# Graph network, layer 1: the rows of one more tile per round come through one-row DMAs with byte offsets in registers

### Which function is being tuned?

```python
# layer 1
h = gelu(x @ W_pre + b_pre)                     # table1 in the kernel: 6250 x 96, float32
msg = h[src] * bases                            # 200000 edges, bases = edge_attr_96
aggr = segment_sum(msg, dst, num_segments=6250)
x1 = x + aggr
y = gelu(gelu(x1 @ W1 + b1) @ W2 + b2)
x = layernorm(x + x1 + y)
```

### What was edited?

Seven tiles of each group were fetched through `src_i` or, in the eighth, by TensorE. Now, in the last group (u = 4) of rounds 1 to 38, the tile before the last is no longer gathered by GpSimd. Its 128 rows come by 128 DMAs of one row (384 bytes) into a new buffer `single`: 70 are issued by SyncE, in five portions of 14 spread over the groups, and 58 by ScalarE, in parts of 15, 15, 15 and 13 behind its copies for groups 1 to 4. Each takes its byte offset from a register; ten registers are loaded at a time. The offsets of all rounds are made once in layer 0: two strided DMAs fetch the source numbers, ScalarE multiplies them by the bytes of a row and stores them in `row_at`. One load for each of the two engines brings a round's offsets. VectorE multiplies the tile by its attributes in an operation of its own, which waits for the row DMAs of both engines, and the rows of the next round wait for it. A second set of offsets, for `table0`, is made and stored too, but nothing reads it.

```diff
@@ -24,6 +24,7 @@
 INT32 = mybir.dt.int32
 INT16 = mybir.dt.int16
 BF16 = mybir.dt.bfloat16
+BYTE = mybir.dt.uint8
 ALU = mybir.AluOpType
 ACT = mybir.ActivationFunctionType
 AX = mybir.AxisListType
@@ -44,6 +45,8 @@
 PART = 7
 ROW3, ROW3_PITCH = 214, 216
 HOTS = 2
+AT_ONCE = 10
+BY_SYNC1 = 70
 
 
 def gnn(nc, x, src, dst, edge_attr, w0, att_src, att_dst, bias0, w_pre, b_pre, w1, b1, w2, b2, out):
@@ -99,6 +102,7 @@
 
         table0 = nc.dram_tensor("table0", (N, D2), FP32, kind="Internal").ap()
         table1 = nc.dram_tensor("table1", (N, D), FP32, kind="Internal").ap()
+        row_at = nc.dram_tensor("row_at", (ROUNDS, 2 * P), INT32, kind="Internal").ap()
 
 
         iota = sb("iota", [P, NP], mybir.dt.int16)
@@ -183,6 +187,11 @@
         run = sb("run", [1, GROUPS])
         win_tab = sb("win_tab", [1, 3, GROUPS + 1], INT32)
 
+        single = sb("single", [P, D])
+        sync_at = upto[:, 0:P].bitcast(INT32)
+        act_at = run[:, 0:P].bitcast(INT32)
+        made_at = rowt[0:ROUNDS, 0, 0:2 * P].bitcast(INT32)
+
         group_no = sb("group_no", [TG, 2], INT32)
         chunk_end = sb("chunk_end", [TG, MCHUNKS], INT32)
         begun = sb("begun", [TG, MCHUNKS, 2])
@@ -325,6 +334,12 @@
         e1_hot, e1_msg, x1_hot = sem("e1_hot"), sem("e1_msg"), sem("x1_hot")
         e1_fed = sem("e1_fed")
 
+        sync_row, act_row, single_free = s_w0, s_dsts, s_tab0
+        sync_at_in, act_at_in = s_x[0], s_x[len(parts) - 1]
+        sync_go, act_go = s_line, s_begun
+        FETCH_ROUNDS = ROUNDS - 1
+        SYNC_ROW1, ACT_ROW1, SINGLE1, SYNC_AT1, ACT_AT1 = 16 * 3, 16 * 6, 1, 16, 32
+
         p_top, p_topb, p_newp = bank[0][0:WIN, 0:P], bank[1][:, 0:WIN], bank[1][:, P:P + WIN]
         p_acc0, px_acc0 = bank[2][0:D1, 0:WIN], bank[2][0:D1, P:P + WIN]
         p_src, p_dst = bank[5][:, 0:TILES], bank[5][:, P:P + WIN]
@@ -472,6 +487,28 @@
 
             return t[bass.ds((it + ahead) * SLOTS * GE, SLOTS * GE)].rearrange("(u e) -> u e", e=GE)
 
+        def rowed(it, u):
+
+            return u == SLOTS - 1 and not first(it) and it is not ROUNDS
+
+        def row_bytes(eng, reg, table, n):
+
+            at = eng.snap(reg, True, min_val=0, max_val=(N - 1) * n * 4)
+            return table.rearrange("n d -> (n d)").bitcast(BYTE)[bass.ds(at, n * 4)].rearrange("(a b) -> a b", a=1)
+
+        def row_place(p, n):
+
+            return single[p:p + 1, 0:n].bitcast(BYTE)
+
+        def fetch_rows(eng, name, numbers, regs_at, table, n, first_row, landed):
+
+            for a in range(*regs_at, AT_ONCE):
+                b = min(a + AT_ONCE, regs_at[1])
+                regs = [eng.alloc_register(f"{name}{k}") for k in range(a, b)]
+                eng.load(regs, numbers[0:1, a:b])
+                for k, reg in enumerate(regs, a):
+                    eng.dma_start(row_place(first_row + k, n), row_bytes(eng, reg, table, n)).then_inc(landed, 16)
+
         def gathered(g, it):
 
             return 16 * (TILES * it + (LAST_T if g is LAST else TILES))
@@ -485,10 +522,12 @@
                 return 16 * (it + 1)
             return 32 * ROUNDS if it is ROUNDS else 32 * it + 16
 
+        assert BOOKED == SLOTS
+
         def gathered1(it, u):
 
-            if u >= BOOKED:
-                return 16 * TILES * (it + 1)
+            if u == SLOTS - 1:
+                return 16 * ((TILES - 2) * it + TILES)
             if it is ROUNDS:
                 return 16 * ((TILES - 1) * (ROUNDS - 1) + TILES + LAST_T)
             return 16 * ((TILES - 1) * it + TILES)
@@ -564,6 +603,14 @@
             sp.dma_start(src_last[0:LAST_E // LAST_T, :], src[LAST * GE:E].rearrange("(p j) -> p j", j=LAST_T))\
                 .then_inc(s_last, 16)
 
+            last_group = src[0:ROUNDS * SLOTS * GE].rearrange("(r e) -> r e", r=ROUNDS)[:, (SLOTS - 1) * GE:SLOTS * GE]
+            sp.dma_start(made_at[:, 0:P].rearrange("r (p j) -> r p j", j=1),
+                         last_group[:, 0:P * (TILES - 1)].rearrange("r (p j) -> r p j", j=TILES - 1)[:, :, TILES - 2:TILES - 1],
+                         allow_slow_non_contiguous=True).then_inc(s_last, 16)
+            sp.dma_start(made_at[:, P:2 * P].rearrange("r (p j) -> r p j", j=1),
+                         last_group.rearrange("r (p j) -> r p j", j=TILES)[:, :, TILES - 1:TILES],
+                         allow_slow_non_contiguous=True).then_inc(s_last, 16)
+
             def store_table():
 
                 with sp.Fori(0, CHUNKS - 1) as c:
@@ -644,9 +691,33 @@
                 if full < b:
                     sp.dma_start(h32[0:N - FULL * P, FULL, :], table1[FULL * P:N, :]).then_inc(landed, 16)
 
+            SHARE1 = -(-BY_SYNC1 // SLOTS)
+            PORTION1 = [(k * SHARE1, min((k + 1) * SHARE1, BY_SYNC1)) for k in range(SLOTS)]
+            AHEAD1 = 3
+
+            def fetch_rows1(it, portion, name):
+                if portion == 0:
+                    sp.wait_ge(sync_at_in, SYNC_AT1 + 16 * it)
+                    sp.sem_inc(sync_go, 1)
+                    sp.wait_ge(single_free, SINGLE1 + it - 1)
+                    sp.sem_inc(sync_go, 1)
+                fetch_rows(sp, f"row1_{name}_", sync_at, PORTION1[portion], table1, D, 0, sync_row)
+
+            def load_rows1(it, u):
+
+                if first(it):
+                    return
+                if u < AHEAD1 and not second(it):
+                    fetch_rows1(it - 1, SLOTS - AHEAD1 + u, it)
+                if u == AHEAD1 - 1:
+                    sp.dma_start(sync_at[:, 0:BY_SYNC1], row_at[bass.ds(it, 1), 0:BY_SYNC1]).then_inc(sync_at_in, 16)
+                if u >= AHEAD1:
+                    fetch_rows1(it, u - AHEAD1, it)
+
             def load1(it, k):
                 for u in range(SLOTS):
                     load_attr(it * SLOTS + u, it, u)
+                    load_rows1(it, u)
                     if u == 0 and not first(it):
                         load_booked_src(it)
                     if first(it) and u == SLOTS - 2:
@@ -664,12 +735,15 @@
                         load_table(c)
 
             store_table()
+            sp.wait_ge(act_at_in, 32)
             rounds(sp, load0, alone=2)
             load_last(e0)
             sp.wait_ge(e0.free, GROUPS + SLOTS)
             round_of(src_i, src, 0, 0, e1.src[0])
             round_of(dst_i, dst, 0, 0, e1.dst[0])
             rounds(sp, load1, alone=2)
+            for k in range(AHEAD1):
+                fetch_rows1(ROUNDS - 1, SLOTS - AHEAD1 + k, "last")
             sp.wait_ge(e1.free, LAST + 1)
             load_last(e1)
             sp.dma_start(attr[0:LAST_E // LAST_T, 0, 0:LAST_T * D],
@@ -700,7 +774,7 @@
 
             def gather_last(e, free, table, width):
 
-                pool.wait_ge(s_last, 16)
+                pool.wait_ge(s_last, 16 * 3)
                 pool.wait_ge(free, LAST + 1)
                 for j in range(LAST_T):
                     row_gather(rows[:, 0, j * width:(j + 1) * width], table, src_last[:, j:j + 1], e.rows[0])
@@ -735,7 +809,7 @@
                     if not first(it):
                         pool.wait_ge(e1.free, it * SLOTS + u + 1)
                         pool.sem_inc(g_go, 1)
-                    for j in range(TILES - booked(it, u)):
+                    for j in range(TILES - booked(it, u) - rowed(it, u)):
                         row_gather(rows[:, u, j * D:(j + 1) * D], table1, src_i[:, k, u, j:j + 1], e1.rows[u])
 
             rounds(pool, gather0, alone=2)
@@ -780,6 +854,12 @@
                 act.activation(zcol[:, u, :], bank[3 + u][:, :], ACT.Copy, scale=SLOPE).then_inc(a_colc, 1)
             act.sem_inc(a_tc, 1)
             every_chunk((1, turned), (0, columns0))
+
+            act.wait_ge(s_last, 16 * 3)
+            act.activation(made_at[:, 0:P], made_at[:, 0:P], ACT.Copy, scale=float(D * 4))
+            act.activation(made_at[:, P:2 * P], made_at[:, P:2 * P], ACT.Copy, scale=float(D2 * 4)).then_inc(s_const, 1)
+            act.wait_ge(s_const, 6)
+            act.dma_start(row_at, made_at).then_inc(act_at_in, 16)
 
             act_lo = [act.alloc_register(f"window{u}") for u in range(SLOTS)]
 
@@ -901,6 +981,7 @@
             act.sem_inc(f_st, 16)
             act.sem_inc(t0.shift, 1)
             away(0, 0, 0, SLIM)
+            act.wait_ge(act_at_in, 32)
             act.wait_ge(a_peak, CHUNKS + RING)
             given(0, 0, 0, SLIM)
             away(1, 0, 1, SLIM)
@@ -970,6 +1051,26 @@
                         act.activation(tab[:, piece(c), 1, :], h32[:, piece(c), :], ACT.Copy).then_inc(h_mid, 1)
                 if g is not LAST:
                     feed(g + 1, it + (u + 1) // SLOTS, (u + 1) % SLOTS)
+                if rowed(it, SLOTS - 1):
+                    if u == 0:
+                        load_row_numbers1(it)
+                    if u < SLOTS - 1:
+                        fetch_rows1(it, u)
+
+            BY_ACT1 = (0, 15, 30, 45, P - BY_SYNC1)
+
+            def load_row_numbers1(it):
+
```

(20 more changed lines are left out.)

### What does the profiler show before the change?

One profiled execution on the slowest core, in us unless ns is written; L12 is line 12 of the kernel. 1 busy time (PEld: TensorE's weight loads), 2 busy tenths in 40 slices (PEclk: granted clock), 3 DMA queues, 4 the chain that ended last, 5 costly groups with the idle time before them and its releaser, 6 DMA issues.

```text
span 3727.0 us, 65212 instructions
## 1 busy us (share of the span) xinstructions
PE 2395.5 (64%) x16704; PEld 1950.3 (52%) x16705; DVE 2436.2 (65%) x6240; ACT 1284.9 (34%) x3893; POOL 2785.0 (75%) x2950
## 2 busy tenths in 40 slices
PE   6433343444344444444445999989988989999888
PEld 3333333333333333333334777777776777777776
DVE  7544444444466666566666777777777778888885
ACT  5433343434455555555553111111111212111222
POOL 7777777777777777777775777777777777777776
PEclk7555555555555555555556999999999999999998
DMA  5222222222222222222223443444444444444443
GB/s 101 44 42 42 42 44 42 44 42 43 42 43 44 43 44 43 43 43 45 44 45 102 90 94 90 95 94 94 94 91 95 93 96 91 96 98 95 93 95 70
DMA packets 336816, 254.46 MB, mean 68 GB/s; under 512 B 239277, under 2 KB 264370, under 8 KB 336539
## 3 DMA queue, kind: packets, MB, share of 16 engines
q0 software_dynamic: 94016, 146.16, 20.3%
q1 hardware_dynamic: 227905, 99.65, 11.5%
q10 hardware_dynamic: 14618, 6.14, 0.6%
HBM read 244.43 MB, written 7.25 MB: 68 GB/s over the span
## 4 chain that ended last, share of the span: by engine, by line
POOL 58%; issue 23%; DVE 6%; PE 4%; ACT 4%; DMA 2%; ACTq 1%; DVEq 1%; POOLq 1%; SPq 0%
POOL rows L699 58%; PE bank L1136 3%; DMA rows<-table,src_i 2%; ACT onehot L796 2%; DVE hot L1555 1%; PE bank L1123 1%; DVE score L1411 1%; ACT L839 0%; ACT pair L816 0%; DVEq L1326 0%; ACTq L788 0%; DMA dst_i<-in_dst_dram 0%; DVE rows L1581 0%; DVE cand L1376 0%; DVE newp L1402 0%
## 5 line engine op out<-in xcount | busy, mean ns | idle before, releaser
L699 POOL DMA_INDIRECT rows<-table,src_i x2850 | 2698.2, 947 | 896.4 <-issue 853.5
L1136 PE MATMUL bank<-node,hot 128*128 128x288 bf16 x9310 | 1226.7, 294 | 29.9 <-issue 15.4
L1045 PE MATMUL bank<-onehot,rows 128*97 128x72 f32 (+1 forms) x3048 | 584.9, 369 | 791.3 <-ACT onehot L826 791.3
L1136 PEld LDWEIGHTS bank<-node,hot 128*128 128x128 bf16 x9310 | 930.2, 101 | 284.0 <-issue 18.7
L1045 PEld LDWEIGHTS bank<-onehot,rows 128*97 128x97 f32 x3048 | 530.7, 281 | 830.8 <-issue 769.1
L1555 DVE TENSOR_SCALAR hot<-node,key 128x642 bf16<-128x642 int16 x1862 | 870.0, 538 | 112.2 <-PE bank L1136 57.1
L950 ACT ACTIVATE pair<-dst_i 128x8 f32 (+1 forms) x196 | 35.2, 180 | 1184.1 <-DVE rows L1581 926.5
L796 ACT ACTIVATE onehot<-iota,far_dst 128x72 f32 (+1 forms) x1564 | 384.3, 328 | 23.2 <-ACT far_dst L793 0.4
L1389 DVE SCALAR_TENSOR_TENSOR other<-onehot,bank 128x576 f32<-128x576 f32 (+1 forms) x196 | 121.6, 621 | 398.6 <-ACT bank L809 308.7
L1123 PE MATMUL bank<-onehot,rows 128*96 128x40 f32 (+1 forms) x3128 | 305.3, 255 | 89.0 <-DVE rows L1586 45.7
L1123 PEld LDWEIGHTS bank<-onehot,rows 128*96 128x96 f32 x3128 | 293.9, 169 | 111.8 <-issue 81.7
(11 more groups left out here) (204 smaller groups left out, 1973.7 us busy)
## 6 DMA issues: line engine op xcount, KB each, us to landing
attr<-in_edge_attr_dram SPq DMA_DIRECT2D x190, 336.0 KB
rows<-table,src_i POOLq DMA_INDIRECT x2850
node<-in_src_dram SPq DMA_DIRECT2D x39, 320.0 KB
attr<-in_edge_attr_dram SPq DMA_DIRECT2D x190, 48.0 KB
table<-x SPq DMA_DIRECT2D x12, 196.0 KB
node<-table SPq DMA_DIRECT2D x8, 288.0 KB, 5.0
table<-rowt ACTq DMA_DIRECT2D x15, 144.0 KB
out_dram<-rowt ACTq DMA_DIRECT2D x15, 144.0 KB
```

Source lines behind the costliest of these rows:

```text
L699: pool.indirect_dma_start(to, None, table, bass.IndirectOffsetOnAxis(ap=at, axis=0)).then_inc(landed, 16)
L1045: last = pe.matmul(total[:, 0:w], rows0(u, it)[:, j, 0:D1], wide(weights, w)[:, j, :], start=j == 0, stop=j == most - 1)
L1136: last = pe.matmul(p_got[t], hot[:, c % HOTS, i, t * P:(t + 1) * P], tab[:, a, :, :].rearrange("p k d -> p (k d)"), start=a == 0, stop=a = ...
```

### How fast was the old version?

| quantity | value |
|---|---|
| time, median of 3 runs | 3727.81 us (3727.69 to 3728.06) |
| the profiled execution: its time, its span | 3728.88 us, 3727.0 us |
| granted TensorE clock, mean of the span | 0.708 |
| busy: POOL, DVE, PE, ACT | 75%, 65%, 64%, 34% |
| chain of waits: POOL (all of it the gathers' line), issue | 58%, 23% |
| DMA, mean over the span | 68 GB/s |

### Faster or slower?

Change in run time: +11.9%.

| | before | after |
|---|---|---|
| time, median | 3728.01 us (3727.02 to 3729.31, 8 runs) | 4176.34 us (4156.02 to 4181.72, 8 runs) |
| ratio of the times | 1 | 1.1189, interval 1.1167 to 1.1211 |
| span of the profiled execution | 3727.0 us | 4173.1 us |

A forecast was written before the change was run, and what follows sets the result against it. The prediction took GpSimd's gathers to set the pace in layer 1, with TensorE close behind. From 3728 us it took off 47.5 us for gathers and added 10 us at the start: about 3691 us, range 3674 to 3815 us.

The forecast's parts named there:

- What there is to gain: Layer 1, GpSimd: one gather of 1.25 us fewer in each of 38 rounds, 47.5 us if GpSimd stays the limit.
- TensorE's 39.3 us of work a round: Layer 1: TensorE's busy time a round against 42.5 us for 34 gathers, leaving it 3.2 us.
- The price of an issue: Row DMAs on SyncE and ScalarE: 0.38 us estimated for each; ScalarE needs 22 us for 58 rows.
- The register loads: SyncE's round: a few us for them, beside 27 us for 70 rows and some 8 us of loads, just under 42.5 us.
- That fits, but narrowly: ScalarE's 22 us for 58 rows, behind each group's product in four of five groups, end before the last group's product.
- The start: Two strided fetches delay the table's stores and so the second round of layer 0, by about 10 us.
- The way to the other side: Issues of 0.45 us or more make ScalarE's rows some 6 us late, TensorE idle: about 3825 us; slower had chance 0.38.

### Why was the prediction wrong?

The forecast was 3691 us with 3674 to 3815 us as the range; the kernel took 4176.3 us. The main cause: the last of the 128 rows of a round (five groups of edges) arrives long after VectorE wants it, 7.4 us in the stretch looked at, because the two engines that fetch them must load the offsets into registers and issue row after row, behind other work of the round. Without the register loads 284 of the 448 us came back. A round, 43.7 us before, became 55.5 us.

- **What there is to gain** was about right. One gather of 1.25 us less in 38 rounds was put at 47.5 us; with the tile neither gathered nor fetched at all the kernel took 3686.4 us (one run), 42.6 us less than before. TensorE's 39.3 us of work a round, which the forecast also counted, does fit: it was busy for 367 of 400 us in that kernel.
- **The price of an issue** was put at 0.38 us. One starts 0.32 us after another (median); with the long ones it is 0.37 us a row on ScalarE and 0.33 us on SyncE, so ScalarE's 22 us for 58 rows were right (21.3 us).
- **The register loads were the step that failed.** The forecast gave SyncE "a few" us a round for them and put none into ScalarE's sum. A load of up to ten registers took 1.4 us on ScalarE and 1.1 us on SyncE (medians), at most 2.4 us, and there are 8 and 10 of them in a round: 12.9 us on ScalarE and 12.6 us on SyncE. With the registers set once and never loaded, all 128 DMAs kept (of ten fixed rows), the time was 3891.8 us: 284 of the 448 us came back. The Trainium skill, "DMA: Bandwidth & Descriptors", section "Latency and other measured facts", puts a floor of about 600 ns under a register load (`tensor_load`). The trace does not bear it out as a floor: the shortest of these loads took 564 ns on SyncE, and the one-register loads that this kernel had all along take half of it, as VectorE's 392 show (ns min/median/max):

```profile
L1427 DVEq TENSOR_LOAD <-win_tab x392: 299/305/625, 51.1 to 4153.5; - x196
```

- **"That fits, but narrowly" was the second failed step.** It compared sums of work with a round's length. The work is tied to events of the round. ScalarE may begin a round's rows only behind its copy after the first group's product, must bring 3.0 us for the load of the offsets first, and must have all there for the fifth group's product; after that TensorE needs 2.8 + 9.6 us and VectorE 0.5 us until the next round's first product. In the round that was looked at ScalarE is at this from 3202.4 to 3241.2 us without a gap. SyncE's last 14 rows wait until the third group has left its slot. With the loads gone and only the sizes of SyncE's portions changed (25, 25, 20 and none late), the time went from 3891.8 to 3762.0 us: 130 us were this wait.
- **TensorE's clock was no term of the forecast.** The 2.8 us above are the sum of 16 matmuls at a granted clock of 0.50 (1.2 GHz), after 8.7 us without work; before the change the same sum took 1.57 us at 1.00 (2.4 GHz). By these numbers I estimate that the slower clock adds 1.26 us to a round, 48 us in all. A late row costs more than the wait for it.
- **Each engine alone was already too slow.** With only SyncE's 70 rows the kernel took 4015.9 us, with only ScalarE's 58 it took 4122.0 us. With the rows at these places in the round and with register loads, moving some from one to the other could not have helped: each had too many already. (Both are of one run.)
- **The start** was to cost 10 us for the strided fetches of source numbers. It cost nothing: layer 1 began at 1985.6 us where it had begun at 1986.4 us, although the DMA share of the first 50 us rose from 0.78 to 1.05.
- **The way to the other side was seen, with a price too small.** A late last row of ScalarE and an idle TensorE were named, with a round of about 46 us and 3825 us. Its condition, 0.45 us or more for an issue with its register loads, was met: issues and loads came to 0.59 us a row on ScalarE and 0.51 us on SyncE. The mechanism is the measured one; its size was wrong, 2.3 us a round where 11.8 were measured, as it left out the wait for the offsets (3.0 us), SyncE's own late rows and the clock. The range ended at 3815 us, below this price, and the chances, 0.38 for slower, rested on the same sum.

What stays open: even without register loads and with early portions the kernel took 3762.0 us, 76 us more than with no fetch at all. The last row of a round then lands 3 to 6 us after its issue, where it was 1.2 to 1.9 us in the changed kernel with its slower pace. With SyncE's last rows issued ahead of the attributes of their slot the landing stayed at 5.7 to 7.3 us, so these attributes are not the reason. The landings in the trace of the kernel without register loads show more. From 3222.9 to 3226.0 us SyncE's rows land 0.36 us apart and ScalarE's between them, so one row lands every 0.18 us, while the two engines together issue one every 0.16 us. 0.18 us is also the commonest distance of two landings in the changed kernel, which reads the 128 rows from offsets of their own, so this pace does not come from the ten repeated rows. Besides, there are pauses in which both engines issue and nothing lands, such as one of 2.3 us from 3210.8 us. Within 10 us up to 61 rows were issued in that kernel, and at most 41 in the changed one. Rows that queue one behind another would account for the growth; no run tested it, and what makes the pauses is open. Whether register loads alone, without DMAs behind them, would hold up a round wasn't measured either.

### What carries over to other kernels?

A DMA whose address sits in a register costs its issue and its share of a register load, here 0.33 to 0.37 us and 0.18 to 0.22 us (12.6 us for 70 rows, 12.9 us for 58), on a sequencer that starts nothing else meanwhile: 128 of them took the place of one gather of 1.25 us, and needed some 70 us of two sequencers. Count such work along the path from the event that allows it to the event that needs it, never against a mean share of busy time, in which a sequencer's issues don't appear at all. Before building such a path, time the round with the transfer left out (the gain's upper bound, here 43 us) and with one engine's part alone (what that part costs).

### What did the runs show of the hardware?

- Loading registers from SBUF is slow: 565 to 2333 ns on SyncE for four or ten registers at a time, 832 to 2377 ns on ScalarE for three, five or ten, with about the same times (832 to 2371 ns) when the other engine fetched no rows. The number of registers does not set the time alone: SyncE's third load of a round, of ten, took 2.25 to 2.28 us in all 38 rounds, and its first, also of ten, 1.10 to 1.17 us. One register took 0.28 to 0.31 us (medians of the loads of ScalarE, VectorE and TensorE in this kernel).
- A DMA of one row of 384 bytes occupied the issuing sequencer for 0.23 us of 0.32 us pitch, on both engines, with up to ten issues in a row. The Trainium skill, "DMA: Bandwidth & Descriptors", section "Issuing engines are not separate DMA queues", says that spreading issues over engines only saves the sequencer's time, "which is usually small relative to the DMA itself". Here one issue (0.32 us) is about a quarter of the 1.2 us that the last landing mostly took. But the landings overlap and the issues of one engine do not: they add up to 21 us a round on ScalarE and 23 us on SyncE, with one landing behind the last.
- After 8.7 us without work TensorE was granted 0.50 of its clock for the 2.8 us that followed; after a shorter wait of 2.7 us, in the kernel with SyncE's rows early, it was 0.50 as well, for 2.76 us.
- Where both engines had rows under way without register loads between, one row landed every 0.18 us, SyncE's and ScalarE's in turn.
- Two strided fetches of some 10,000 four-byte elements in the first 50 us delayed nothing that could be measured at the start of layer 1.
